# An LSTM step on eight cores: other gate pairs, logits in a bank of their own, turns in 32-column tiles, preparing after the copy of c

## The edit

The banks are regrouped: forget and input gate (128 columns) come first, then the cell candidate (64), then the logits (4 columns, alone in a bank that replaces the unused `fill` bank), then the output gate (64). The logits are reduced by a VectorE maximum over the four columns, no longer by ScalarE; on VectorE that is the first operation of the step, then come vv, `sel` and uu. Each turn is made of four 32-column matmuls where there were two of 64 columns, and each bias part of four where there was one. All preparing of the next group is moved from between h parts and turns to behind the spreading of c at the end of the step.

```diff
...
 KROWS = len(PAIRS) * HD
 HF = C // 2
-IG, LOGITS, LF = slice(0, 2 * HF), slice(2 * HF, 2 * HF + S), slice(2 * HF, 3 * HF + S)
-F, O, FO = slice(2 * HF + S, 3 * HF + S), slice(3 * HF + S, 4 * HF + S), slice(2 * HF + S, 4 * HF + S)
+FI, G, O, LOGITS = slice(0, 2 * HF), slice(2 * HF, 3 * HF), slice(3 * HF, 4 * HF), slice(4 * HF, 4 * HF + S)
 GATES = 4 * HF + S
 LEAD = 2.0 ** 64
...
-            over, behind = sb("over", [C, S], on=p), sb("behind", [C, 1], on=p)
-
-            g_ig, g_lf, g_o = ([ps(f"{n}{i}", on=p) for i in range(2)] for n in ("g_ig", "g_lf", "g_o"))
-            cr, fill = ps("cr", on=p), ps("fill", on=p)
-            s_pl = sem("place_ready")
-            s_ig, s_m, s_f, s_o = sem("ig_ready"), sem("modules_behind"), sem("logits_f_ready"), sem("o_ready")
-            s_tig, s_tf, s_to, s_cc = sem("ig_tanh"), sem("f_tanh"), sem("o_tanh"), sem("c_copied")
+            behind = sb("behind", [C, 1], on=p)
+
+            g_fi, g_g, g_o = ([ps(f"{n}{i}", on=p) for i in range(2)] for n in ("g_fi", "g_g", "g_o"))
+            cr, lo = ps("cr", on=p), ps("logits", on=p)
+            s_pl, s_lo = sem("place_ready"), sem("logits_ready")
+            s_fi, s_m, s_g, s_o = sem("fi_ready"), sem("modules_behind"), sem("g_ready"), sem("o_ready")
+            s_tfi, s_tg, s_to, s_cc = sem("fi_tanh"), sem("g_tanh"), sem("o_tanh"), sem("c_copied")
...
             def chosen_c(t):
-                at = HF + S + B * (t % GROUP)
-                return g_lf[t // GROUP % 2][:, at:at + B]
+                at = 2 * HF + B * (t % GROUP)
+                return g_fi[t // GROUP % 2][:, at:at + B]
...
                 def keep_clock(n):
-                    nc.tensor.matmul(fill[:, 0:n], busy[:, 0:C], busy[:, 0:n], start=True, stop=True)
+                    nc.tensor.matmul(lo[:, 0:n], busy[:, 0:C], busy[:, 0:n], start=True, stop=True)
                 def bias_part(bank, cols):
-                    nc.tensor.matmul(bank[:, 0:cols.stop - cols.start], place[:, :], bp[:, cols],
-                                     start=True, stop=False, skip_group_check=True)
+                    for s in range(S):
+                        nc.tensor.matmul(bank[32 * s:32 * s + WIN, 0:cols.stop - cols.start], place[:, 32 * s:32 * s + WIN], bp[:, cols],
+                                         start=True, stop=False, skip_group_check=True)
                 def x_part(bank, cols, k, half):
...
                 def prepare(k, stage):
-                    ig, lf, o = g_ig[k % 2], g_lf[k % 2], g_o[k % 2]
+                    fi, g, o = g_fi[k % 2], g_g[k % 2], g_o[k % 2]
                     if stage == 0:
-                        bias_part(ig, IG)
-                        bias_part(lf, LF)
+                        bias_part(fi, FI)
+                        bias_part(g, G)
                         bias_part(o, O)
-                        x_part(ig, IG, k, 0)
-                    if stage == 1:
-                        x_part(ig, IG, k, 1)
-                        x_part(lf, LF, k, 0)
-                    if stage == 2:
-                        x_part(lf, LF, k, 1)
+                    if stage in (1, 2):
+                        x_part(fi, FI, k, stage - 1)
+                        x_part(g, G, k, stage - 1)
+                    if stage == 3:
                         x_part(o, O, k, 0)
-                    if stage == 3:
                         x_part(o, O, k, 1)
+                        bias_part(lo, LOGITS)
+                        x_part(lo, LOGITS, k, 0)
+                        x_part(lo, LOGITS, k, 1)
                 def state_part(bank, t, cols):
...
                 def c_logits(t):
                     at, m = WIN * (t // GROUP), ROW * (t % GROUP + 1)
                     for s in range(S):
-                        nc.tensor.matmul(g_lf[t // GROUP % 2][32 * s:32 * s + m, 0:S], cs[:, at:at + m], wc[:, s, :],
+                        nc.tensor.matmul(lo[32 * s:32 * s + m, 0:S], cs[:, at:at + m], wc[:, s, :],
                                          start=False, stop=False, skip_group_check=True)
                 def turn(bank, stat, which):
-                    for half in range(2):
-                        last = nc.tensor.matmul(bank[HF * half:HF * (half + 1), :], stat[:, :], which[:, half:ROW:2],
+                    for q in range(4):
+                        half, at = q // 2, 32 * (q % 2)
+                        last = nc.tensor.matmul(bank[32 * q:32 * (q + 1), :], stat[:, at:at + 32], which[:, half:ROW:2],
                                                 start=False, stop=True, skip_group_check=True)
                     return last
...
                     prepare(0, stage)
                 for t in range(T):
                     k, tt = divmod(t, GROUP)
-                    ig, lf, o = g_ig[k % 2], g_lf[k % 2], g_o[k % 2]
+                    fi, g, o = g_fi[k % 2], g_g[k % 2], g_o[k % 2]
                     if t:
                         pe.wait_ge(s_cc, t)
                         c_logits(t)
                         pe.wait_ge(s_h, t)
-                        state_part(lf, t, LF).then_inc(s_f, 1)
-                        state_part(ig, t, IG).then_inc(s_ig, 1)
+                        state_part(fi, t, FI).then_inc(s_fi, 1)
+                        state_part(g, t, G).then_inc(s_g, 1)
+                        state_part(lo, t, LOGITS).then_inc(s_lo, 1)
                         state_part(o, t, O).then_inc(s_o, 1)
                     else:
-                        nc.tensor.matmul(cr[:, 0:HF], hs[:, 0:C], hs[:, 0:HF], start=True, stop=True).then_inc(s_ig, 1)
-                    if k + 1 < GROUPS:
-                        prepare(k + 1, tt)
-                    if FILL:
-                        keep_clock(FILL)
+                        nc.tensor.matmul(cr[:, 0:HF], hs[:, 0:C], hs[:, 0:HF], start=True, stop=True).then_inc(s_fi, 1)
                     nxt = (tt + 1) % GROUP
                     which = sel[tt][:, ROW * nxt:ROW * (nxt + 1)] if t else const(K_SEL0)[:, ROW:2 * ROW]
...
                         for s in range(S):
                             last = nc.tensor.matmul(cr[32 * s:32 * s + ROW * (nxt + 1), 0:HF], spread, (c2 if t else uu)[:, :], start=True, stop=True)
                         last.then_inc(s_crep, 1)
+                    if k + 1 < GROUPS:
+                        prepare(k + 1, tt)
             @block.scalar
             def _(act):
                 nc.scalar.preload_act_table(ACT.Tanh)
                 for t in range(T):
                     k = t // GROUP
-                    ig, lf, o = g_ig[k % 2], g_lf[k % 2], g_o[k % 2]
+                    fi, g, o = g_fi[k % 2], g_g[k % 2], g_o[k % 2]
+
+                    act.wait_ge(s_fi, t + 1)
+                    nc.scalar.activation(tfi[:, :], fi[:, FI], ACT.Tanh).then_inc(s_tfi, 1)
                     if t:
-                        act.wait_ge(s_f, t)
-                        nc.scalar.activation(over[:, :], lf[:, 0:S], ACT.Relu, accum_out=behind[:, :]).then_inc(s_m, 1)
-                        nc.scalar.activation(tf[:, :], lf[:, S:S + HF], ACT.Tanh).then_inc(s_tf, 1)
-
-                    act.wait_ge(s_ig, t + 1)
-                    nc.scalar.activation(tig[:, :], ig[:, 0:2 * HF], ACT.Tanh).then_inc(s_tig, 1)
+                        act.wait_ge(s_g, t)
+                    nc.scalar.activation(tg[:, :], g[:, 0:HF], ACT.Tanh).then_inc(s_tg, 1)
                     if t:
                         act.wait_ge(s_o, t)
...
                     if t:
+                        dve.wait_ge(s_lo, t)
+                        nc.vector.tensor_reduce(behind[:, :], lo[:, 0:S], AX, ALU.max).then_inc(s_m, 1)
+
+                        dve.wait_ge(s_tfi, t + 1)
+                        dve.wait_ge(s_crep, t)
+                        nc.vector.scalar_tensor_tensor(vv[:, :], tfi[:, 0:HF], 1.0, cr[:, 0:HF], ALU.add, ALU.mult).then_inc(s_v, 1)
+
                         dve.wait_ge(s_m, t)
                         nc.vector.tensor_scalar(sel[tt][:, ROW * nxt:ROW * (nxt + 1)], const(K_PICK)[:, ROW * tt:ROW * (tt + 1)], behind[:, 0:1], 0.5,
                                                 ALU.is_gt, ALU.mult).then_inc(s_sel, 1)
-                        dve.wait_ge(s_tf, t)
-                        dve.wait_ge(s_crep, t)
-                        nc.vector.scalar_tensor_tensor(vv[:, :], tf[:, :], 1.0, cr[:, 0:HF], ALU.add, ALU.mult).then_inc(s_v, 1)
-
-                    dve.wait_ge(s_tig, t + 1)
+                    dve.wait_ge(s_tg, t + 1)
                     if t == 1:
                         dve.wait_ge(s_crep, t)
-                    nc.vector.scalar_tensor_tensor(uu[:, :], tig[:, 0:HF], 1.0, tig[:, HF:2 * HF], ALU.add, ALU.mult).then_inc(s_u, 1)
+                    nc.vector.scalar_tensor_tensor(uu[:, :], tfi[:, HF:2 * HF], 1.0, tg[:, :], ALU.add, ALU.mult).then_inc(s_u, 1)
                     if t:
                         if t + 1 < T:
...
-    gates = [0, 2, 1, 3]
+    gates = [1, 0, 2, 3]
```

(22 more changed lines are left out.)

## The program it belongs to

```python
def step(carry, x_t):
    h, c = carry
    logits = concatenate([h, c, x_t]) @ W_sel.T + b_sel
    onehot = one_hot(argmax(logits), 4)
    g_all = einsum('bi,sgi->bsg', x_t, W_ih) + einsum('bh,sgh->bsg', h, W_hh) + b_ih + b_hh
    i, f, g, o = split(einsum('bsg,bs->bg', g_all, onehot), 4)
    c2 = sigmoid(f) * c + sigmoid(i) * tanh(g)
    h2 = sigmoid(o) * tanh(c2)
    return (h2, c2), h2
# x is (32, 500, 64); h and c have 128 elements; 496 steps follow one another
```

## Where the time went without the edit

| | before |
|---|---|
| median time (3 runs) | 1666.76 us (1666.75 to 1669.55) |
| profiled execution | 1660.61 us, span of its slowest core 1658.8 us |
| spans of the cores | 1617.3 to 1658.8 us |
| TensorE matmul busy | 1500.9 us (90%), 46164 instructions |
| VectorE busy | 635.4 us (38%) |
| ScalarE busy | 690.0 us (42%) |
| granted TensorE clock, 1000 to 1100 us | 1.00 |
| instruction queue q8 | 363 packets, 5.95 MB |

### Profiler output for the unedited kernel

How to read it: one execution, slowest core, us unless ns; L and a number is a source line. 1 busy time by engine, 2 the same in 40 slices (tenths; PEclk the granted TensorE clock), 3 DMA queues, 4 the chain that set the end, 5 groups by cost and what they waited for, 6 DMA issues and landing times.

```text
span 1658.8 us, 100650 instructions; the slowest of 8 cores (1617.3 to 1658.8 us)
## 1 busy us (share of the span) xinstructions
PE 1500.9 (90%) x46164; PEld 1151.0 (69%) x46164; DVE 635.4 (38%) x2783; ACT 690.0 (42%) x3750; POOL 66.7 (4%) x172
## 2 busy tenths in 40 slices
PE   8963999989999999999999999999899999999998
PEld 3341666667777777777777777777777777777777
DVE  1253457523333333333333333333333333333333
ACT  2242447734444444444444444444344444444444
POOL 2031111100000000000000000000000000000000
PEclk9965559979999999999999999999999999999999
DMA  9106133000000000000000000000000000000000
GB/s 229 42 29 169 25 51 51 2 2 5 6 5 6 5 6 5 6 5 6 5 6 5 6 5 6 5 6 5 6 5 6 5 6 5 6 5 6 5 6 6
DMA packets 15779, 31.90 MB, mean 19 GB/s; under 512 B 2444, under 2 KB 10780, under 8 KB 15100
## 3 DMA queue, kind: packets, MB, share of 16 engines
q1 hardware_dynamic: 15356, 25.46, 7.1%
HBM read 19.36 MB, written 6.09 MB: 15 GB/s over the span
## 4 chain that ended last, share of the span: by engine, by line
issue 73%; PE 5%; POOL 1%; DVE 0%; ACT 0%; POOLq 0%; DVEq 0%
PE g_ig L898 1%; PE g_lf L911 1%; PE g_lf L898 1%; POOL ob L854 1%; PE g_o L898 0%; PE cr L963 0%; PE g_lf L905 0%; PE fill L861 0%; PE g_ig L872 0%; PE g_o L911 0%; PE g_lf L872 0%; PE g_o L872 0%; PE g_ig L865 0%; PE cr L920 0%; ACT tig L979 0%
## 5 line engine op out<-in xcount | busy, mean ns | idle before, releaser
L898 PE MATMUL g_ig<-wh,hs 128*16 128x128 f32 (+3 forms) x7920 | 332.7, 274 | 17.7 <-issue 17.0
L1002 DVE TENSOR_SCALAR sel<-kc,behind 128x8 f32<-128x8 f32 x495 | 114.6, 231 | 451.4 <-ACT over L975 451.4
L898 PE MATMUL g_o<-wh,hs 128*16 128x64 f32 (+3 forms) x7920 | 230.7, 220 | 25.1 <-issue 24.6
L975 ACT ACTIVATE over<-g_lf 128x4 f32<-128x4 f32 x495 | 85.8, 173 | 370.9 <-PE g_lf L898 370.9
L898 PE MATMUL g_lf<-wh,hs 128*16 128x68 f32 (+3 forms) x7920 | 228.2, 227 | 8.2 <-issue 7.4
L898 PEld LDWEIGHTS g_ig<-wh,hs 128*16 128x16 f32 (+3 forms) x7920 | 206.6, 100 | 32.6 <-issue 32.2
L898 PEld LDWEIGHTS g_o<-wh,hs 128*16 128x16 f32 (+3 forms) x7920 | 186.0, 100 | 35.1 <-issue 34.8
L986 ACT ACTIVATE tc<-g_lf 128x4 f32<-128x4 f32 x496 | 86.4, 174 | 293.8 <-PE g_lf L911 293.6
L1020 DVE SCALAR_TENSOR_TENSOR hs<-g_o,tc 128x4 f32<-128x4 f32 x496 | 80.6, 163 | 267.6 <-ACT tc L986 258.1
L979 ACT ACTIVATE tig<-g_ig 128x128 f32<-128x128 f32 x496 | 138.1, 278 | 73.4 <-PE g_ig L898 39.6
L963 PE MATMUL cr<-c,sel 128*24 128x64 f32 (+3 forms) x3952 | 158.5, 226 | 5.2 <-issue 5.2
(11 more groups left out here) (138 smaller groups left out, 2082.9 us busy)
## 6 DMA issues: line engine op xcount, KB each, us to landing
X<-x_dram SPq DMA_DIRECT2D x31, 250.0 KB, 10.7
q_stack<-q_scratch SPq DMA_DIRECT2D x24, 124.0 KB
k_stack<-k_scratch SPq DMA_DIRECT2D x24, 124.0 KB
v_scratch<-vt SPq DMA_DIRECT2D x4, 496.0 KB
vx<-v_scratch SPq DMA_DIRECT2D x4, 496.0 KB
q_scratch<-parts SPq DMA_DIRECT2D x4, 372.0 KB
k_scratch<-parts SPq DMA_DIRECT2D x4, 372.0 KB
wx<-w_ih_dram SPq DMA_DIRECT2D x1, 1040.0 KB
```

The costliest lines, as they stand in the source:

```text
L898: last = nc.tensor.matmul(bank[32 * s:32 * s + m, 0:n], hs[:, at:at + m], wh[:, s, half, cols], start=False, stop=True, skip_group_check=True)
L975: nc.scalar.activation(over[:, :], lf[:, 0:S], ACT.Relu, accum_out=behind[:, :]).then_inc(s_m, 1)
L1002: nc.vector.tensor_scalar(sel[tt][:, ROW * nxt:ROW * (nxt + 1)], const(K_PICK)[:, ROW * tt:ROW * (tt + 1)], behind[:, 0:1], 0.5, ALU.is_gt ...
```

## A guess before measuring

The prediction took a serial ring through TensorE, ScalarE and VectorE as the bound: 1.83 + 0.75 + 0.32 = 2.90 us, plus 0.10 for stalls, against 2.63 us a step; over 495 steps +183 us, so 1850 us, range 1750 to 2000.

## Measured

The edit cost 33.3% of the run time.

The changed kernel takes 2223.48 us (median of 4 runs, 2215.16 to 2231.41) against 1666.98 us for the kernel before: ratio 1.3333, 95% interval 1.328 to 1.3386. It is slower by 556.5 us, far above the forecast of 1850 us and above its range.

What follows compares the result with a forecast made beforehand.

Steps and rivals of the forecast that it cites:

- Direction and counts: Whole kernel: slower, chance 0.86; a step has some 38% more matmul instructions from turns, logits and bias.
- Stalls as an addition of 0.10 us a step: TensorE's idle times marked issue grow with the added matmul instructions; 0.10 us a step stays unhidden.
- ring of waits: Recurrent loop: a serial ring through TensorE, ScalarE and VectorE sets the pace, 2.63 us a step before the change.
- new idle time: Idle time the change gives TensorE, expected to hide the growth of issue stalls except 0.10 us a step.
- VectorE's queue puts the uu turn at 1.83 us after the h parts instead of 1.54: Between h parts and uu turn: maximum, vv, sel and uu queue behind the logits, adding 0.29 us.
- Preparing behind the copy of c adds its own length, 0.32 us, as there is no room behind the turn: Behind the turn: preparing put ahead of the c logits, which end exactly when h is there, adds mean 0.32 us.
- So 2.90 us for a step without stalls: One loop step: 1.83 us to the uu turn, 0.75 to the next h parts, 0.32 of preparing.

## Review

### Why the prediction was wrong

The main cause of the measured outcome is the supply of instructions to TensorE. They arrive in blocks of 128 matmul instructions, each with its weight load, and TensorE stands idle where it has used up a block before the next has come: these idle times, which the profile marks "issue", are called stalls here. The kernel before already ran close to that limit, with 33.8 matmul instructions a microsecond, one block per 3.77 us. The change raised a step from 89 to 124 of them, and the changed kernel still runs at 33.4 a microsecond. In its trace 282 pairs of stalls stand one block apart, on average 3.84 us, with exactly one instruction packet between their ends, and the second stall ends 1.42 us after that packet. The 17464 added matmul instructions at 33.8 a microsecond are 517 us of the 556.5 us. Two runs show that it is cause and not company: turns in four 32-column matmuls instead of two of 64, put alone into the kernel before, made it 172 us slower (1822.88 against 1650.44 us) through 12 instructions a step, and taking the same 12 out of the changed kernel brought its ratio to the kernel before from 1.333 to 1.248, about 141 us.

What the forecast said, step by step:

- **Direction and counts.** Slower, and 38% more matmul instructions a step: right (89 to 124 is 39%).
- **Stalls as an addition of 0.10 us a step.** This step failed and made the miss. The forecast saw the stalls and that they would grow, but took them for a small surcharge on a ring of waits, most of it hidden in the new idle time. They were the limit itself: in the changed kernel the weight loads stand idle with the mark issue for 353 us in 1400 us, 0.94 us a step, where before it was 124 us in 1000 us, 0.33 us a step. The trace of before held the sign: stalls in the middle of any group of matmuls, one block or a whole number of blocks apart (3.5 to 4.1 us for one), and one instruction packet of 16.4 KB per 3.77 us. Multiplying the step by 124 / 89 would have given 3.67 us; measured are 3.71.
- **VectorE's queue puts the uu turn at 1.83 us after the h parts instead of 1.54.** The mechanism is there: maximum, vv, `sel` and uu stand one behind another. The size was too large for the clock that was assumed: at a granted clock of 1.00 and without a stall it took 1.73 us (median of 113 steps of the changed kernel), since the four start within 0.35 us. At the lower clock level, 1.2 GHz, it took 2.37 us (median of 40).
- **Preparing behind the copy of c adds its own length, 0.32 us, as there is no room behind the turn.** Mis-sized at the full clock. From the uu turn to the next h parts it took 0.76 us with two x quarters in between (1206.66 to 1207.42 us), where it had been 0.75 us with none: the wait for the copy of c, 0.18 us in the trace of before, and for h was long enough to hold them. An earlier step, where the granted clock had fallen to 0.50 (1202.53 to 1203.35 us), took 1.16 us for the same (1202.19 to 1203.35 us). With that move alone the kernel before went up by 2.6%, to 1693.99 us, which is 0.09 us a step.
- **So 2.90 us for a step without stalls.** At the full clock it was too much: 12 steps of the changed kernel ran wholly at it without a stall, and took 2.46 us on average. At the lower level 15 such steps took 3.49 us, and all 50 without a stall, at either level or both, 3.05 us. That 2.90 comes near this mean is luck: two terms were too large, and the lower clock was not foreseen. What the changed kernel would take without the limit of supply stays open, since its clock would be another too.
- **The lower clock** (0.84 granted in the loop, 1.00 before) was not in the forecast. Under the limit of supply it cost nothing that can be seen: with dummy matmuls in TensorE's wait it was 0.96, and the kernel took 2236.45 us, 1.6% more by its ratio. About 39 us of the 556.5 are not covered by the count. The move of the preparing alone cost 43 us in the kernel before, which would cover them; that it is this in the changed kernel was not isolated.

The Trainium skill, "Runtime: NRT & Kernel Launch", section "Instruction fetch mechanics", says that instructions come in 16 KiB blocks of 256, the next page being fetched while the current one executes, and that the cost of crossing a boundary is mostly hidden. The block of 128 matmuls and 128 weight loads between two stalls agrees. That it is hidden does not hold here: a block used up in less than about 3.8 us is waited for, 0.94 us a step in the changed kernel, and the measurement decides.

### What to carry to other kernels

Before pricing a change to a loop of many small matmuls, divide the matmul instructions of a long stretch by its time, and compare with the packets of the instruction queue. If idle time marked issue recurs every so many instructions wherever they stand, the loop is bound by instructions and not by its waits: count what a change adds in TensorE instructions, where an fp32 matmul counts twice, and price it at the measured rate. In such a loop, fewer and wider matmuls gain even where narrow ones take no longer (12 instructions a step were 172 us), and a reordering that keeps the count moves little (the preparing moved alone, 43 us). Such a limit can also hide a lower clock: with 112 instead of 124 instructions a step, steps at 1.2 GHz took 3.83 us, longer than the supply would ask (3.27 us), though this was not isolated.

### What was not expected of the hardware

- The instruction supply of TensorE is slow and steady: one 16.4 KB packet per 3.77 us with 265 packets in 1000 us, 3.83 us in the changed kernel, 3.73 us in the kernel with 32-column turns. The transfer of a packet is 1.1 us of that. The rest is 1.3 us from the end of a stall to the start of the next packet and 1.4 us from the packet's end to the end of the next stall. The fetches follow one another where they might overlap; why is open.
- Short runs within a block are much faster than the supply: in the trace of before 16 matmuls of 68 columns issued in 0.20 us (1202.37 to 1202.57 us), which is why a single step looks bound by its waits and only a long stretch shows the limit.
- A granted clock of 0.50 throughout the loop, with matmuls marked busy for 835 of 900 us, in the kernel with 53 instead of 89 instructions a step. The kernel before has 922 of 1000 us busy at a granted clock of 1.00, so the busy share in the records does not tell which clock is granted.
